# Edge loop of a graph layer: GpSimd's wait amid a group of gathers, for a landing instead of for TensorE's sum

## What was changed

The wait of GpSimd amid each group, before the fifth gather, was on `sum_done` (TensorE's sum of the same group of the tile before). It is now on a new semaphore `front[g]`, which the first three gathers of the group raise when they land; the others raise `landed[g]` as before. ScalarE and VectorE, which waited on `landed[g]` for the whole group, now wait on both. Some semaphores that engines raise without anybody waiting on them (`pool_turn`, `sp_turn`, `dve_turn`) become one. The place of the wait, before gather 4, is that of before (`GROUPS[g] // 2` is 4 in every group).

```diff
+FRONT = (3, 3, 3, 3)
+PAUSE = (4, 4, 4, 4)
...
+        self.front = [sem(f"front{g}") for g in range(NG)]
...
                     for k in range(GROUPS[g]):
-                        if k == GROUPS[g] // 2:
-                            pool.wait_ge(sum_done, (t - 1) * NG + g + 1)
+                        if k == PAUSE[g]:
+                            pool.wait_ge(front[g], (t + 1) * (16 * FRONT[g]))
                             pool.sem_inc(pool_turn, 1)
                         pool.indirect_dma_start(gat[:, GSTART[g] + k, :], None, table,
-                                                bass.IndirectOffsetOnAxis(ap=idx[g][:, k:k + 1], axis=0)).then_inc(landed[g], 16)
+                                                bass.IndirectOffsetOnAxis(ap=idx[g][:, k:k + 1], axis=0)).then_inc(
+                                                    front[g] if k < FRONT[g] else landed[g], 16)
...
             def sources(t, g):
                 act.wait_ge(turned_up, t + 1)
-                act.wait_ge(landed[g], t * (16 * GROUPS[g]))
+                if FRONT[g]:
+                    act.wait_ge(front[g], t * (16 * FRONT[g]))
+                act.wait_ge(landed[g], t * (16 * (GROUPS[g] - FRONT[g])))
...
-                dve.wait_ge(landed[g], (t + 1) * (16 * n))
+                if FRONT[g]:
+                    dve.wait_ge(front[g], (t + 1) * (16 * FRONT[g]))
+                dve.wait_ge(landed[g], (t + 1) * (16 * (n - FRONT[g])))
...
-        pool_turn = sem("pool_turn")
-        sp_turn = sem("sp_turn")
+        pool_turn = sp_turn = finish.turn_taken
```

More of the change, by code:

```diff
@@ L882, in gathers @@
             pool.indirect_dma_start(self.gat[:, GSTART[g] + k, :], None, self.table,
-                                    bass.IndirectOffsetOnAxis(ap=self.idx[g][:, k:k + 1], axis=0)).then_inc(self.landed[g], 16)
+                                    bass.IndirectOffsetOnAxis(ap=self.idx[g][:, k:k + 1], axis=0)).then_inc(
+                                        self.front[g] if k < FRONT[g] else self.landed[g], 16)
 class Steps:
@@ L1197, in stage3 @@
         edges_in, cast_ready, turned_up = opening.edges_in, opening.cast_ready, opening.turned_up
-        idx_ready, landed, rel_ready = opening.idx_ready, opening.landed, opening.rel_ready
+        idx_ready, front, landed, rel_ready = opening.idx_ready, opening.front, opening.landed, opening.rel_ready
         row_in, apart_ready, hotT_ready = opening.row_in, opening.apart_ready, opening.hotT_ready
-        pool_turn = sem("pool_turn")
-        sp_turn = sem("sp_turn")
+        pool_turn = sp_turn = finish.turn_taken
         hot_ready = sem("hot_ready")
@@ L1520, in __init__ @@
         self.sent, self.listed = sem("sent"), sem("listed")
-        self.dve_turn = sem("dve_turn")
+        self.turn_taken = sem("turn_taken")
     def constants(self, pool):
@@ L1572, in average @@
         link(dve.tensor_tensor(num, num, self.xn[:, :], ALU.add))
-        dve.sem_inc(self.dve_turn, 1)
+        dve.sem_inc(self.turn_taken, 1)
         link(dve.bn_stats(self.stats1[:, :], num))
-        dve.sem_inc(self.dve_turn, 1)
+        dve.sem_inc(self.turn_taken, 1)
         link(dve.bn_aggr(self.mv1[:, :], self.stats1[:, :]))
@@ L1776, in last_tiles @@
         ps_route = pb("ps_route_l", [P, 512])
-        sp_turn = sem("sp_turn_l")
+        sp_turn = finish.turn_taken
         dve_chain = sem("dve_chain_l")
```

## The computation

```python
hh = (x @ W).reshape(n, H, D)                       # n = 6250, H = 8, D = 32
scores = leaky_relu(s_src[src] + s_dst[dst], negative_slope=0.2)
e = exp(scores - segment_max(scores, dst)[dst])
alpha = e / segment_sum(e, dst)[dst]
msgs = hh[src] * alpha[:, :, None]
out = segment_sum(msgs, dst).reshape(n, H * D) + x  # then layernorm, elu, residual
y = x + _gnn(_layernorm(x))
topk_vals, topk_idx = top_k(_layernorm(y) @ gate_w + gate_b, 2)
result = y + _ffn(...)                              # weighted sum of the two experts, layernorm
```

## Where the time went without the edit

| | before |
|---|---|
| median of 3 runs | 3278.76 us (3277.62 to 3279.05) |
| profiled execution, its time | 3273.9 us |
| profiled execution, span | 3272.2 us |
| mean granted TensorE clock | 0.772 of full speed |
| busy: TensorE, VectorE, ScalarE, GpSimd | 1831.9, 1678.1, 1139.1, 1852.6 us |
| the gathers (L1265), 1632 | 1551.3 us busy, 951 ns each |
| the plain write of `table`, 128 KB, issue to landing | 1.7 us |

### Its profile

One profiled execution on the slowest core, in us unless ns is written; L12 is line 12 of the kernel. 1 busy time (PEld: TensorE's weight loads), 2 busy tenths in 40 slices (PEclk: granted clock), 3 DMA queues, 4 the chain that ended last, 5 costly groups with the idle time before them and its releaser, 6 DMA issues. The chain is left out here.

```text
span 3272.2 us, 43550 instructions
## 1 busy us (share of the span) xinstructions
PE 1831.9 (56%) x9190; PEld 1491.6 (46%) x9191; DVE 1678.1 (51%) x3940; ACT 1139.1 (35%) x2125; POOL 1852.6 (57%) x1944
## 2 busy tenths in 40 slices
PE   6244445445555455454554545555455436999975
PEld 5133334334434344343443434434344326999864
DVE  7554555545555455554555645556455543333346
ACT  4223243233332333323333233332333312443342
POOL 2456566666666666666666666666666613555520
PEclk9676777777677776777777777777777768999987
DMA  5443344344344343434434344343443436333343
GB/s 190 113 114 112 113 114 129 108 124 124 106 127 121 110 124 107 127 108 124 126 109 128 107 122 125 107 128 106 124 125 107 126 68 223 107 103 101 101 164 112
DMA packets 179756, 393.55 MB, mean 120 GB/s; under 512 B 52144, under 2 KB 100576, under 8 KB 173448
## 3 DMA queue, kind: packets, MB, share of 16 engines
q0 software_dynamic: 93984, 273.52, 29.4%
q1 hardware_dynamic: 69512, 105.33, 10.6%
q10 hardware_dynamic: 16224, 14.30, 1.7%
HBM read 356.52 MB, written 36.47 MB: 120 GB/s over the span
## 5 line engine op out<-in xcount | busy, mean ns | idle before, releaser
L1265 POOL DMA_INDIRECT gat<-table,idx x1632 | 1551.3, 951 | 909.1 <-issue 442.9
L1363 PE MATMUL ps_sum<-msg,hot 128*128 128x264 f32 x3332 | 1118.1, 508 | 691.2 <-DVE msg L1410 405.0
L1363 PEld LDWEIGHTS ps_sum<-msg,hot 128*128 128x128 f32 x3332 | 844.0, 259 | 906.0 <-issue 707.6
L1410 DVE TENSOR_TENSOR msg<-gat,ps_weight 128x2304 f32<-128x2304 f32 x196 | 473.4, 2415 | 581.3 <-ACT ps_weight L1322 426.1
L1277 ACT ACTIVATE hotT<-dst_row,neg_id 128x4352 bf16<-128x4352 int16 x48 | 188.2, 3921 | 517.2 <-DMA dst_row<-dst_half 482.0
L1349 PE MATMUL ps_look<-dst_split,hotT 128*128 (+1 forms) x1666 | 80.9, 191 | 486.0 <-ACT hotT L1279 396.2
L1349 PEld LDWEIGHTS ps_look<-dst_split,hotT 128*128 128x128 bf16 x1666 | 67.3, 101 | 505.7 <-issue 496.2
L1407 DVE TENSOR_TENSOR hot<-ps_own,rel 128x1152 f32<-128x1152 f32 x196 | 251.0, 1281 | 0.0
L1562 DVE TENSOR_TENSOR num<-acc,ps_sum 128x264 f32<-128x264 f32 x49 | 21.0, 429 | 412.7 <-PE ps_sum L1363 255.0
L2095 PE MATMUL ps_ht<-xT,w_t 128*128 128x128 f32 x1712 | 213.2, 278 | 3.5 <-issue 2.0
L1322 ACT ACTIVATE ps_weight<-score 128x72 f32<-128x72 f32 x196 | 44.1, 225 | 480.0 <-DVE score L1401 444.3
(11 more groups left out here) (398 smaller groups left out, 2160.5 us busy)
## 6 DMA issues: line engine op xcount, KB each, us to landing
dst_row<-dst_half SPq DMA_DIRECT2D x49, 1088.0 KB
gat<-table,idx POOLq DMA_INDIRECT x1666
b_t<-in_L_ffn_b_dram ACTq DMA_DIRECT2D x107, 128.0 KB
w_sb<-in_L_ffn_w_dram SPq DMA_DIRECT2D x6, 2048.0 KB, 12.5
listing<-list_f SPq DMA_DIRECT2D x736, 0.5 KB
back<-chosen SPq DMA_DIRECT2D x5, 1792.0 KB, 7.8
table<-rows SPq DMA_DIRECT2D x49, 128.0 KB, 1.7
y_rows<-y SPq DMA_DIRECT2D x49, 128.0 KB
```

What stands on the lines that cost most here:

```text
L1265: pool.indirect_dma_start(gat[:, GSTART[g] + k, :], None, table, bass.IndirectOffsetOnAxis(ap=idx[g][:, k:k + 1], axis=0)).then_inc(landed ...
L1363: last = pe.matmul(ps_sum[:, 0:SUM], hot[:, m, k, :], msg[:, m, k, :], start=(g == 0 and k == 0), stop=(g == NG - 1 and k == n - 1))
L1410: dve.tensor_tensor(msg[:, m, 0:n, 0:D].rearrange("p j (h d) -> p j h d", d=HD), gat[:, j:j + n, 0:D].rearrange("p j (h d) -> p j h d", d=HD),
```

## Timing with the edit

Run time went up by 4.5%.

The changed kernel took 3432.26 us (median of 10 runs, 3407.51 to 3472.39) against 3278.91 us for the kernel before (10 runs, 3271.82 to 3288.21). The ratio is 1.0449, 95% interval 1.0413 to 1.0485: 4.5% slower. The profiled execution of the changed kernel took 3476.76 us, above the median, so its profile shows the loss enlarged: 202.8 us of span, where the medians differ by 153.4 us.

What follows compares the result with a forecast made beforehand. It took a closed cycle through SyncE as the bound, 7.0 + 10.1 + 31.9 = 49.0 us a lap, unshortened by the change; with only DMA contention left, between 3242 and 3302 us, it forecast 3274 us, range 3240 to 3300.

Steps and rivals of the forecast that it cites:

- GpSimd does not set the lap: Loop over tiles: a closed cycle through SyncE, ScalarE and VectorE sets about 49 us a lap, not GpSimd.
- The new wait: GpSimd amid each group: waiting for the third gather's landing was estimated at 0.3 to 2 us, 1 to 8 a lap.
- GpSimd would run ahead and then wait for messages: Edge loop: GpSimd runs up to 6 us a lap ahead, then waits for the last group's messages instead.
- none of this shortens the cycle by itself. What is left is contention: Gathers are used over 10 us after landing; only DMA sharing remains, where 0.2 us a lap would be 9 us.
- The contention that it did name: DMA engines: denser gathers stretch SyncE's 31.9 us by 0.5 us a lap, 23 us over 46 laps; slower had 0.25.
- the forecast of the slower side, 3302 us: Kernel time if gathers stretch SyncE's part by 0.5 us a lap, 23 us over 46 laps; chance of slower 0.25.

## Review

### Why the prediction was wrong

It forecast 3274 us, 3240 to 3300, with chances of 0.37 on faster, 0.38 on no change and 0.25 on slower. The measured time is 3432.26 us, 4.5% over the kernel before (interval 4.1 to 4.9%).

- That GpSimd does not set the lap, and that SyncE, ScalarE and VectorE close it, was right for the kernel before: ScalarE waited for the landing of the row of destinations in 41 laps between 400 and 2600 us, 470.2 us in total.
- The new wait was sized rightly: 0.3 to 2 us a group were estimated, and a pause shows as 1.39 us of idle time, 1.1 us over the usual gap of 0.3.
- That GpSimd would run ahead and then wait for messages was right: that wait went from 66.2 to 323.2 us between 400 and 2600 us.
- The step that failed is "none of this shortens the cycle by itself. What is left is contention", with a shift of tenths of a microsecond in the DMA engines. It took the old pause for idle time of an engine with slack. The pause did work: while it lasted, GpSimd issued no gather, and TensorE's completions, held back until then, reached the other engines. In the kernel before, a sum that ended at 1518.33 was signalled at 1524.29, 1.9 us after GpSimd had stopped. With the new wait the signal of TensorE's look-ups, on which ScalarE's pass over the row waits too, came as late as 19.1 us after their end in one lap, and the way from the request for the row of destinations to ScalarE's pass grew from 6.4 to 14.6 us a lap. The transfer, to which the prediction looked, did not grow: the row landed 5.8 us after the request before and 5.4 us after (medians), and it then lay for 10.9 us instead of 0.7 us until the look-ups were signalled. With the rest of the lap shorter by 3.9 us, 4.4 us in 46 laps make the 203 us by which the two profiled spans differ.
- The contention that it did name was the wrong one. For a slower kernel it looked to gathers that stretch SyncE's writes of the expert lists, in the DMA engines. But the stretch of the list writes became shorter (34.5 to 30.1 us), and a kernel without a wait amid the group lost as much with rows of 16 floats (3641.68 us) as with rows of 272 (3627.23 us). So the forecast of the slower side, 3302 us, was far too small: it had no term for signals that come late.

The main cause, as the runs show it: GpSimd's gathers, issued without a pause in which they drain, delay what the other engines see of TensorE's completions. Of what was varied, only the pause moved the time: without a pause it is 3627.23 us, with 1.1 us and a gather in flight (the changed kernel) 3432.26 us, with 2.35 us and all four gathers landed 3306.66 us, and with the old wait on TensorE's sum and all else of the change kept 3275.43 us. The kernel with all four landed has no tie to TensorE, which rules out that the tie itself was needed; it is 0.9% over the kernel before, and what is left fits the pauses that now pace the loop, 51.9 us a lap against 51.0.

What stays open: what it is between GpSimd and TensorE that holds the signals, whether the gathers in flight or GpSimd's issuing of them does it, and what lets a signal through: in the changed kernel half of the late signals of sums (38 of 76) came while GpSimd was issuing. The trace speaks for late signals and against late matmuls, since in one lap of the changed kernel TensorE began work at 1636.10 that stands, in its program, behind look-ups signalled at 1641.59; no run tested that. Nor was it tried whether a pause of GpSimd by time alone does as much as one for landings, and part of what four landings bring may be that sums then end soon after a pause.

### What to carry to other kernels

A wait of an engine off the critical path may be what lets others' signals through; before it is shortened, look at what is released right after it, on every engine. If consumers of TensorE start long after the shown end of its matmuls while GpSimd issues indirect gathers back to back, try a pause of GpSimd in which all its gathers land: here it took back 320 of the 352 us that a kernel without a pause lost, and a pause that left one gather in flight took back 195. Where such a pause is best placed was not tried. Making the gathers smaller did not help here.

### What the runs showed of the hardware that was not expected

- With the wait on TensorE's sum a completion of TensorE was signalled 4.4 to 5.9 us late (medians) after six or seven back-to-back gathers, and without a wait 10.9 to 13.3 us late after nine to twelve. With a pause for all four landings none of 123 sums, ended two to six gathers after it, was over 0.5 us late. Gathers of 64 bytes a row cost the kernel as much as those of 1088 (3641.68 against 3627.23 us).
- With a pause for all four landings, a fourth gather started at 1510.02 had landed by 1513.72, when GpSimd went on: at most 3.7 us from the start of its issue, of which 0.95 us is the issue and 2.75 us idle time. The Trainium skill, in "DMA: Bandwidth & Descriptors", section "Anatomy of one DMA — SWDGE (gpsimd) path", gives about 2.0 us of fixed cost for a transfer issued from GpSimd. The 3.7 us here, for 128 rows of 1088 bytes, are an upper bound from one gather and agree with it only in so far as they are longer.
